# An own order for the last group's attention and FFN in a two-layer gated cross-attention kernel

## What was changed

The last group's steps (and the FFN of the pair before it) get planned times of their own, counted from the group's first score step, with 2.5 us a quad, 10 us a row and 20 us a pair. From the step after the last `back` on, all steps but `s` rotate over four banks (two former banks of the experts' FFN are added), while `s` keeps its two. The extra products before `s` and `pt` go; those before `back`, `nxT`, `q`, and before the last pair's `f_xt` and `f_ht`, stay.

```diff
-TAIL_STEPS = TG * HB + 4
-TAIL_FILL = {"s": 1, "pt": 2, "back": 6, "nxT": 3, "q": 3, "wo": 20, "f_u": 28}
+TAIL_FILL = {"back": 6, "nxT": 3, "q": 3, "wo": 20, "f_u": 28}
 LAG1 = 6.0
+LAST_ROW, LAST_PAIR = B - TG, NPAIR - TG // 2
+LAST_T0, PACE = GROUP * (NG - 1) + 119.2, 2.5
+PE_LAST = {"s": 0, "pt": 3.5, "pv": 6.1, "rT": 11.4, "wo": 14.4, "f_xt": 34.4, "f_g": 35.2, "f_u": 35.9, "f_ht": 48.3, "f_dn": 50.3}
+ACT_LAST = {"exp": 1.7, "pt": 4.3, "rT": 11.8, "f_xt": 34.8, "f_g": 36, "f_ht": 48.6}
+DVE_LAST = {"mask": -3.0, "max": 0.5, "rs": 11.0, "o": 14.0, "wo": 14.8, "f_ln": 25.0, "f_x0": 27.0, "f_x2": 29.6, "f_gu": 36.6,
+            "f_h0": 39.1, "f_h2": 42.3, "f_dn": 51.8}
+POOL_LAST = {"f_ln": 25.9, "f_x1": 28.9, "f_x3": 30.3, "f_h1": 40.8, "f_h3": 43.4}
+SP_LAST = {"v": -6.0, "m": -12.0, "store": 53.8}
+LAST_LATER = {"f_g": 1.4, "f_u": 1.4, "f_gu": 1.4, "f_ht": 0.4}
...
-def in_order(table):
+def paced(what, i, t):
+
+    if what in EACH["quad"] and i >= LAST_ROW * HB:
+        return LAST_T0 + t + PACE * (i - LAST_ROW * HB)
+    if what in EACH["pair"] and i >= LAST_PAIR - 1:
+        return LAST_T0 + t + 2 * HB * PACE * (i - LAST_PAIR)
+    if what in LAST_LATER and i >= LAST_ROW - 2:
+        return LAST_T0 + t + 2 * HB * PACE * (i // 2 - LAST_PAIR) + LAST_LATER[what] * (i % 2)
+    if what in EACH["row"] and i >= LAST_ROW - (what in ("rT", "rs", "o", "wo")):
+        return LAST_T0 + t + HB * PACE * (i - LAST_ROW)
+    return None
+
+def in_order(table, last):
...
+    timed = [(t if what not in last or (p := paced(what, i, last[what])) is None else p, what, i) for t, what, i in timed]
...
-        s_at, other_at = numbered(pe_order, {"s"}), numbered(pe_order, M_STEPS - {"s"})
+        freed = m_at["back", NG - 1]
+        banks, held, turns = M + [U[1], Y], {}, [0] * (NM + 2)
+        s_ring, ring = itertools.cycle((0, 1)), itertools.cycle((2, 3))
+        for step in m_at:
+            if m_at[step] == freed + 1:
+                ring = itertools.cycle((2, 3, 4, 5))
+            k = next(s_ring if step[0] == "s" else ring)
+            held[step], turns[k] = (k, turns[k]), turns[k] + 1
 
         def m_bank(step):
 
-            n, k = (s_at[step], s_at[step] % 2) if step[0] == "s" else (other_at[step], 2 + other_at[step] % 2)
-            return M[k], m_emptied[k], n // 2
+            k, earlier = held[step]
+            return banks[k], m_emptied[k], earlier
...
-                if (what in ("s", "pt") and i >= B * HB - TAIL_STEPS) or (what in ("back", "nxT", "q") and i == NG - 1):
+                if what in ("back", "nxT", "q") and i == NG - 1:
                     keep_clock(TAIL_FILL[what])
```

More of the change, by code:

```diff
@@ L3 @@
 from contextlib import ExitStack
+import itertools
 fp32 = mybir.dt.float32
@@ L296, in flamingo_kernel @@
         gate_places, pool_gates = sem("gate_places"), sem("pool_gates")
-        m_full, m_emptied = sem("m_full"), [sem(f"m_emptied{i}") for i in range(NM)]
+        m_full, m_emptied = sem("m_full"), [sem(f"m_emptied{i}") for i in range(NM + 2)]
         stats1, ve1_made, rstd1_done, ln1_done = sem("stats1"), sem("ve1_made"), sem("rstd1_done"), sem("ln1_done")
@@ L325, in flamingo_kernel @@
         NP = len(pieces)
-        pe_order, act_order, dve_order, pool_order, sp_order = (in_order(t) for t in (PE_AT, ACT_AT, DVE_AT, POOL_AT, SP_AT))
+        pe_order, act_order, dve_order, pool_order, sp_order = (
+            in_order(t, last) for t, last in ((PE_AT, PE_LAST), (ACT_AT, ACT_LAST), (DVE_AT, DVE_LAST), (POOL_AT, POOL_LAST), (SP_AT, SP_LAST)))
         m_at = numbered(pe_order, M_STEPS)
-        s_at, other_at = numbered(pe_order, {"s"}), numbered(pe_order, M_STEPS - {"s"})
+        freed = m_at["back", NG - 1]
[6 more added lines that the diff above has]
+            held[step], turns[k] = (k, turns[k]), turns[k] + 1
         def m_bank(step):
-            n, k = (s_at[step], s_at[step] % 2) if step[0] == "s" else (other_at[step], 2 + other_at[step] % 2)
-            return M[k], m_emptied[k], n // 2
+            k, earlier = held[step]
+            return banks[k], m_emptied[k], earlier
         def m_given_back(step):
```

## What the kernel has to compute

```python
x = x + tanh(g_xattn[0]) * top2_moe_relu(layernorm(x), routed_by=ctx)      # 8 experts, 512 wide
x = x + tanh(g_ffn[0])   * top2_moe_swiglu(layernorm(x))                   # 4 experts, 512 wide
x = x + tanh(g_xattn[1]) * attention(layernorm(x), ctx, ctx, mask)         # 16 heads of 8
x = x + tanh(g_ffn[1])   * fp4_mlp(layernorm(x))                           # 128 -> 352 -> 128
# attention: scores = q k^T / sqrt(8), masked, softmax, times v, output projection
# fp4_mlp: inputs and weights of each of its linears are rounded to a 4-bit grid in blocks of 16
```

## Where the time went without the edit

| | before |
|---|---|
| median of 3 runs | 1152.3 us (1138.53 to 1153.42) |
| the profiled execution | 1152.02 us, span 1150.2 us |
| PE (TensorE) busy | 955.6 us, 83% |
| DVE (VectorE) busy | 763.3 us, 66% |
| ACT (ScalarE) busy | 555.5 us, 48% |
| POOL (GpSimd) busy | 406.1 us, 35% |
| copy of the transposes, ACT, 128x512 | 598 ns mean, x128 |
| granted TensorE clock, mean | 0.907 |

### One profiled run, no edit

One profiled execution on the slowest core, in us unless ns is written; L12 is line 12 of the kernel. 1 busy time (PEld: TensorE's weight loads), 2 busy tenths in 40 slices (PEclk: granted clock), 3 DMA queues, 4 the chain that ended last, 5 costly groups with the idle time before them and its releaser, 6 DMA issues.

```text
span 1150.2 us, 17686 instructions
## 1 busy us (share of the span) xinstructions
PE 955.6 (83%) x5068; PEld 657.3 (57%) x5068; DVE 763.3 (66%) x2664; ACT 555.5 (48%) x1743; POOL 406.1 (35%) x501
## 2 busy tenths in 40 slices
PE   6541499998298898899899899899989989998786
PEld 6320388887255565566556556556655655655564
DVE  3526376655366588698588779868868877764435
ACT  2632266655022465555456555545545655553541
POOL 3377533333603115233432613533353232331320
PEclk9875599999599898999899999989999999996869
DMA  9699677663430001102202102110220200200000
GB/s 264 227 365 349 211 263 283 238 243 142 58 43 21 13 9 19 26 10 33 40 6 40 33 11 31 30 25 11 33 40 5 40 10 8 40 8 9 10 1 10
DMA packets 126516, 93.68 MB, mean 81 GB/s; under 512 B 77546, under 2 KB 105684, under 8 KB 121684
## 3 DMA queue, kind: packets, MB, share of 16 engines
q1 hardware_dynamic: 121268, 82.05, 26.2%
q0 software_dynamic: 4096, 8.40, 2.7%
q10 hardware_dynamic: 1056, 2.10, 0.6%
HBM read 59.46 MB, written 33.06 MB: 80 GB/s over the span
## 4 chain that ended last, share of the span: by engine, by line
PE 56%; DVE 17%; POOL 10%; issue 8%; ACT 8%; DMA 2%; SPq 0%; DVEq 0%; POOLq 0%; ACTq 0%
PE Y L1310 7%; PE U L1146 6%; PE U L1147 6%; PE U L1150 6%; POOL xs_dram L528 5%; PE M L1360 5%; PE M L1354 4%; PE M L1387 3%; ACT pr L773 3%; PE OA L1372 2%; DVE xin L982 2%; PE U L1156 2%; PE M L1399 2%; DVE M L1084 2%; DVE h L1024 1%
## 5 line engine op out<-in xcount | busy, mean ns | idle before, releaser
L773 ACT ACTIVATE pr<-M,nmax 128x128 f32<-128x128 f32 x512 | 180.5, 370 | 58.0 <-DVE nmax L1084 57.7
L778 ACT ACTIVATE pT<-M 128x512 f32<-128x512 f32 x128 | 76.5, 598 | 198.0 <-PE M L1360 198.0
L1084 DVE CUSTOM_DVE_ANT_0 M<-M,mneg 128x128 f32<-128x128 f32 x512 | 132.6, 320 | 48.1 <-PE M L1354 47.2
L1310 PE MATMUL Y<-h,w_f 128*128 128x512 f32 x256 | 140.8, 637 | 0.0
L1146 PE MATMUL U<-xn_hi,w_hi 128*128 128x512 f32 x256 | 125.4, 490 | 6.7 <-DVE h L1028 4.8
L1024 DVE SCALAR_TENSOR_TENSOR h<-h,U 128x512 f32<-128x512 f32 x128 | 87.6, 684 | 48.9 <-ACT h L744 48.8
L744 ACT ACTIVATE h<-U 128x512 f32<-128x512 f32 x128 | 76.5, 597 | 63.9 <-PE U L1150 56.2
L1147 PE MATMUL U<-xn_hi,w_lo 128*128 128x512 f32 x256 | 107.2, 419 | 0.0
L773 ACT ACTIVATION_READ_ACCUMULATOR pr<-M,nmax 128x1 f32 x512 | 107.1, 209 | 0.0
L1150 PE MATMUL U<-xn_lo,w_hi 128*128 128x512 f32 x256 | 106.7, 417 | 0.0
L1360 PE MATMUL M<-ident,pr 128*128 128x128 f32 x512 | 89.6, 302 | 18.4 <-ACT pr L773 14.8
(11 more groups left out here) (316 smaller groups left out, 2111.2 us busy)
## 6 DMA issues: line engine op xcount, KB each, us to landing
wt<-w_dram SPq DMA_DIRECT2D x23, 1024.0 KB, 4.8
w_dram<-wt SPq DMA_DIRECT2D x8, 1024.0 KB, 7.9
xs_dram<-xr SPq DMA_DIRECT2D x1, 5888.0 KB, 20.0
ys_dram<-acc SPq DMA_DIRECT2D x12, 256.0 KB, 2.4
key_stack<-k_dram SPq DMA_DIRECT2D x48, 64.0 KB
wt<-k_dram SPq DMA_DIRECT2D x48, 64.0 KB
ys_dram<-part SPq DMA_DIRECT2D x11, 256.0 KB, 2.6
pr<-in_L_xattn_W SPq DMA_DIRECT2D x8, 256.0 KB, 6.2
```

What stands on the lines that cost most here:

```text
L773: done = nc.scalar.activation(pr[i % 2][:, c], bank[:, c], ACT.Exp, bias=nmax[i % 4][:, r:r + 1], scale=-1.0, accum_out=rsum[b % 2][:, HB ...
L778: nc.scalar.activation(pT[i % 2][:, :], bank[:, :], ACT.Copy).then_inc(emptied, 1)
L1084: ins = nc.vector.tensor_tensor_reduce(bank[:, c], bank[:, c], mneg[i // HB % 2][:, :], 1.0, BIG, ALU.add, ALU.min, nmax[i % 4][:, r:r + 1])
L1310: nc.tensor.matmul(Y[:, :], w2_f[:, e, cs], h32[i % 3][:, :], start=(c == 0), stop=(c == FC - 1)).then_inc(down_done, 1)
```

## A guess before measuring

Bound: in the last group's attention, one quad's chain after another, 87 us. Neither TensorE's bound (42 plus 20 us) nor the higher clock's was taken: 57 to 60 us, tail unchanged; 1152.3 - 28 = 1124 us, range 1110 to 1138.

## On the chip

New time over old: 0.9878, so faster.

The changed kernel takes 1131.04 us in the median of four runs (1124.78 to 1132.91) against 1151.09 us before (four runs, 1138.53 to 1153.42). The ratio is 0.9878, with a 95% interval of 0.9831 to 0.9925: faster by 1.2%, about 14 us, and so within 2%. An execution over 1.5% above the fastest of its kernel counts as slow and is left out of the ratios.

What follows compares the result with a forecast made beforehand.

Steps and rivals of the forecast that it cites:

- the three extra products off each quad: Last group's attention: three extra TensorE products leave each of 16 quads, about 1.8 us a quad at the lower clock.
- 57 to 60 us for the stretch: From the last group's first score product to its last row's output projection: 57 to 60 us in place of 87.
- 42 us of TensorE's work for the quads: Last group's attention: TensorE's work for 16 quads at the lower clock, roughly 42 us.
- 20 us for the FFN at the lower clock: Same stretch: the FFN of two pairs and the projections, put at 20 us more.
- some of it: Same stretch: waits in order and a row awaiting an earlier store cost part of the gain; no size given.
- The price of a quad: TensorE's time for one quad of heads in the last group at the lower clock: 2.6 us.
- the way to the other side: Stretch and tail: TensorE waits, clock stays low, FFN over GpSimd delays rows; only 15 us won, 1137 us; within 2%: 0.29.
- The store was named: In the stretch, a row must await an earlier store before its slot is free; costs some gain, no size given.
- The tail keeps its 25 us and its extra products: From the last row's output projection to the end, one pair's chain through VectorE: stays 25 us, extra products kept.

## Afterwards

### Why the prediction was right in direction and range, and wrong in size

**The main cause.** The kernel became 1.2% faster (ratio 0.9878, 0.9831 to 0.9925) because, in the profiled executions, the attention of the last group, which nothing else overlaps, took 65.9 us in place of 87.1 from its first score product to its last output projection. A quad of heads no longer runs scores, extra products, transposes, copy and values as one chain, but has its steps next to those of its neighbours. This mechanism was forecast, and the time of 1131.0 us lies in the range of 1110 to 1138. The forecast was 28 us won; measured were 14 us by the ratio, 20 by the medians and 16 by the stages of the profiled executions. The largest chance, 0.68, was put on a gain of over 2%, which did not come.

**Extra products and order are not two gains that add.** The forecast took the three extra products off each quad, about 1.8 us, and let the quads run ahead besides. With the old order kept and only the extra products left out, the kernel took 0.9913 of the time before; with the new order and banks and the extra products kept, 0.9890; with both, 0.9878. The intervals of these ratios overlap. By one profiled execution each, timed from the last product of the experts' FFN, which stands ahead of the changed order, to the end, the gains are 9.7, 12.7 and 16.2 us. So each alone brings more than half, as both act on the same chain. In the new order the extra products also gave something back: with them kept the first row took 6.2 us longer, but the clock was at its upper level from 1070 us on, the later rows were shorter by 3.7 us, and 2.5 us was the whole price in the stretch.

**"57 to 60 us for the stretch": the step that fell short first.** The stretch is the time from the last group's first score product to its last output projection; it measured 65.9 us. The forecast added up 42 us of TensorE's work for the quads and 20 us for the FFN at the lower clock, took something off for the upper clock, and let waits cost "some of it". The price of a quad was right: 2.67 us from one to the next at the lower level, where 2.6 was forecast. TensorE was busy 54.6 us of the stretch, at a mean granted clock of 0.64, and idle 11.3 us. These waits are the term that was too small. The largest are 4.4 us for the row's reciprocals from VectorE and 2.7 us for the exponentials from ScalarE, by the waits of the trace; from 1071 to 1082 us TensorE goes from step to step without a gap. That 62 us of work at the lower clock comes near 65.9 is chance: it leaves out the waits and the upper clock at the end.

**The clock.** The forecast read it in one window of the kernel before, 99.5% busy at 0.50, as that of its whole stretch; that stretch had 0.71 in the mean. It named the lower level as the way to the other side, and that is what came: 0.50 from 1040 to 1080 us, with TensorE 86 to 95% busy. In the new order a row took 20.3 us at the lower level and, with the extra products kept, 12.6 and 13.5 us at the upper one; four such rows would make about 52 us, an estimate.

**What the work is worth.** With three of four transposes and value products left out of each quad of the last group, TensorE's busy time in the stretch fell by 7.8 us, to 46.8, at the same mean clock, and the stretch by 4.8, to 61.1 us. So in that single execution some three fifths of the work taken off came off the stretch, and the rest turned into waits: the bound is TensorE's work and the waits between the engines together. No run removed the waits, or changed the clock with all else kept.

**The store was named, and its cost stays open.** The forecast counted a row's wait for an earlier store against the gain. The wait came, 5.4 us of VectorE. With the store sent out ahead of the loads it was gone, and the time from the last product of the experts' FFN to the end stayed at 117.6 us, with the later rows slower at a lower clock. In the timed runs that kernel was at 0.9814, so a gain of some tenths of a per cent is not excluded.

**"The tail keeps its 25 us and its extra products": the second step that failed.** From the last output projection to the end it took 32.0 us. The 20 extra products ahead of the last pair's first transposes ran, in the kernel before, beside VectorE's work on that pair. Now they stand behind the pair before, which finishes late, and end 4.7 us after the rows that the transposes need. Without these 20 products the tail was 28.2 us, 3.8 less. In the five executions of the new order that kept them it was 30.0 to 32.3 us, in the two of the old order 25.0 and 26.1. Of the rest, 2.3 us are the last pair's statistics waiting for GpSimd, still busy with the pair before. The forecast moved the attention up and left the tail as it was; the FFN of the pair before no longer ends ahead of the last row.

Added up from the profiled executions: 2.0 won ahead of the stretch, 21.2 in it, 7.0 lost in the tail, 16.2 us. The strongest way to the other side, 15 us won and 1137 us, had the size nearly right by the ratio; its low clock was there in the stretch, though in the later part of the last pair's FFN it was not (0.53 from 1100 to 1110 us, 1.00 from 1110 to 1120).

### What to carry to other kernels

When a stage is shortened, price the next one again: what was hidden behind its slowness (filler work, a neighbour's chain) can come to lie on the path, as 20 extra products did here that cost 3.8 us of the tail. Where two measures act on the same chain, forecast them together and not as a sum. And where work is taken off an engine to see whether it is the bound, read first by how much its busy time fell: here it was 7.8 us, and not the 18 that the count of products had promised.

### What the runs showed of the hardware

- The clock stayed at the lower level through long busy stretches: 0.50 in a window where TensorE was busy 10.00 of 10 us (extra products kept, 1040 to 1050 us), and in the changed kernel for 40 us at 86 to 95% busy. The run with the extra products was back at 1.00 by 1070 us, the changed kernel only after 1080.
- A value product in four parts, each into its own 32 partitions of the result, took 0.66 us at the lower clock; with three of the parts left out it took 0.64 us.
- A VectorE copy that takes 0.23 us took 1.35 us where it began 0.11 us after a GpSimd operation of 1.39 us and ended with it. In the changed kernel, on the last row's path:

```profile
1095.57 1.39 POOL L593 TENSOR_TENSOR h_v<-hh,h_rcp 128x704 f32<-128x704 f32 x1 [16.26 <-DVE h_rcp L990]
1095.68 1.35 DVE L1123 COPY rwide<-rinv 128x128 f32<-128x128 f32 x1
```

The last row's copy took 1.35 us in every run of the new order, and 0.23 us in both runs of the old one, where the two did not meet. The Trainium skill ("SBUF — State Buffer", Who interferes with whom) says that VectorE and GpSimd share a pair of SBUF ports, and that a copy can be made to wait for it until a GpSimd instruction has ended; the trace agrees.
